# One ordering change in a fused S4 convolution + SwiGLU/LoRA kernel: a weight piece and two raw input groups in other places of the load queue, and half of an adapter table split in another place

### Which function is being tuned?

```python
# x: (128, 32, 512) f32; length, adapter: (128,) int
# stage 0: a 512-tap causal convolution for each of the 32 channels, with a skip and a length mask
K = 2 * Re(einsum('hn,hnl->hl', Ct, exp(dtA * arange(512))))      # kernels from the S4 parameters
y = causal_conv(x, K) + x * D                                      # (B, 32, 512)
x = x + y * (arange(512) < length[:, None, None])
# stage 1: SwiGLU with a rank-16 adapter for each sequence, 512 -> 1376 -> 512
gate = x @ W_gate.T + 0.5 * (x @ A_gate[ad].T) @ B_gate[ad].T
up   = x @ W_up.T   + 0.5 * (x @ A_up[ad].T)   @ B_up[ad].T
act  = silu(gate) * up
x = x + act @ W_down.T + 0.5 * (act @ A_down[ad].T) @ B_down[ad].T
```

### What does the change do?

Raw x_r is kept as four separate views of `stage`: groups 0 and 1 lie in the half that block 0 of split B will fill, groups 2 and 3 in the other half. ScalarE therefore splits block 0 after two x_r groups are used, ahead of the first convolution group's sums, and VectorE makes its low parts after the first and the second group. In the queue, weight piece 1 goes ahead of the first strips, x_r group 2 between the first and second strips, and x_r group 3 ahead of the third strips. The pair copies of block 0 wait for block 0's split alone.

```diff
@@ -164,7 +164,9 @@
 
         kd_zeros = tf[0:2 * NHG].rearrange("p q n -> p (q n)").bitcast(F16)[:, 0:(P - 1) * HG]
 
-        xr_raw = stage[:, 0:2 * XR].bitcast(F32)
+        XQ = 2 * XR // NHG
+        xr_at = (0, XQ, 4 * FF, 4 * FF + XQ)
+        xr_raw = [stage[:, a:a + XQ].bitcast(F32) for a in xr_at]
         b_dense = stage[:, :].rearrange("p (s e f) -> p s e f", s=2, e=2)
         ad_rows = stage[:, 0:4 * FF].bitcast(F32).rearrange("p (i n) -> p i n", i=2)
         bd_raw = stage[:, 4 * FF:4 * FF + 2 * NGRP * NL].bitcast(F32).rearrange("p (q n) -> p q n", q=NGRP)
@@ -577,7 +579,7 @@
                 dve.wait_ge(s_xrh, q + 1)
                 heads = slice(q * HG, (q + 1) * HG)
                 v.scalar_tensor_tensor(xr_l[:, heads].rearrange("p h n -> p (h n)"),
-                                       xr_raw[:, q * XR // NHG:(q + 1) * XR // NHG], S_X,
+                                       xr_raw[q], S_X,
                                        xr_h[:, heads].rearrange("p h n -> p (h n)"),
                                        ALU.mult, ALU.subtract).then_inc(s_xrl, 1)
 
@@ -650,20 +652,20 @@
             w_low(0)
             conv_add(0)
             x1_low(0)
+            b_low(0, 0)
             w_low(1)
             xr_low(2)
             conv_add(1)
             x1_low(1)
+            b_low(0, 1)
             xr_low(3)
-            b_low(0, 0)
             conv_add(2)
-            b_low(0, 1)
+            b_low(1, 0)
             x1_low(2)
+            b_low(1, 1)
             w_low(2)
             conv_add(3)
-            b_low(1, 0)
             x1_low(3)
-            b_low(1, 1)
             w_low(3)
             for jq in range(2):
                 pair_b_low(jq)
@@ -746,7 +748,7 @@
 
             def xr_high(q):
 
-                raw = xr_raw[:, q * XR // NHG:(q + 1) * XR // NHG]
+                raw = xr_raw[q]
                 act_e.wait_ge(s_xr[q], 16)
                 s.activation(xr_h[:, q * HG:(q + 1) * HG].rearrange("p h n -> p (h n)"), raw, ACT.Copy,
                              scale=S_X).then_inc(s_xrh, 1)
@@ -814,6 +816,7 @@
 
             def b_high(i):
                 act_e.wait_ge(s_gb[i], 16)
+                act_e.wait_ge(s_xrl, 2 * (i + 1))
                 s.activation(b_dense[:, i, 0], b_raw[i], ACT.Copy, scale=S_W).then_inc(s_bh, 1)
 
             def conv_low(g):
@@ -828,6 +831,7 @@
                 act_e.wait_ge(s_x1, g + 1)
                 s.activation(group_xs(g, 0), group_x1(g), ACT.Copy, scale=S_X).then_inc(s_xh, 1)
 
+            b_high(0)
             conv_low(0)
             x1_high(0)
             w_high(1)
@@ -835,8 +839,6 @@
             conv_low(1)
             x1_high(1)
             xr_high(3)
-            act_e.wait_ge(s_xrl, NHG)
-            b_high(0)
             b_high(1)
             conv_low(2)
             x1_high(2)
@@ -1124,7 +1126,7 @@
 
             def xr_load(q):
                 n = XR // NHG
-                sp.dma_start(xr_raw[:, q * n:(q + 1) * n], xr[:, q * n:(q + 1) * n]).then_inc(s_xr[q], 16)
+                sp.dma_start(xr_raw[q], xr[:, q * n:(q + 1) * n]).then_inc(s_xr[q], 16)
 
             xr_load(0)
             sp.wait_ge(s_zero, 2)
@@ -1139,6 +1141,7 @@
             sp.wait_ge(s_kl, 1)
             kernel_store(sp, 0)
             x_load(0)
+            w_load(1)
             sp.wait_ge(s_kz, 16)
 
             def strips_in(g):
@@ -1146,12 +1149,11 @@
                 strip_load(sp, g)
 
             strips_in(0)
+            xr_load(2)
             strips_in(1)
-            w_load(1)
-            xr_load(2)
             x_load(1)
+            xr_load(3)
             strips_in(2)
-            xr_load(3)
             x_load(2)
             sp.wait_ge(s_kw[NHG - 1], 16)
             sp.wait_ge(s_y, 1)
@@ -1171,13 +1173,14 @@
             high, low = ((0, 0), (32, 0)), ((64, 1),)
             sp.wait_ge(s_k, NHG)
             w_load(3)
-            sp.wait_ge(s_bh, 2)
+            sp.wait_ge(s_bh, 1)
             for jq in range(4):
                 pair_b(0, jq, high)
             w_load(4)
             sp.wait_ge(s_bl, 2)
             for jq in range(4):
                 pair_b(0, jq, low)
+            sp.wait_ge(s_bh, 2)
             for jq in range(4):
                 pair_b(1, jq, high)
             for i in range(EARLY, len(PIECES)):
```

### What did one profiled run look like?

One profiled execution on the slowest core, in us unless ns is written; L12 is line 12 of the kernel. 1 busy time (PEld: TensorE's weight loads), 2 busy tenths in 40 slices (PEclk: granted clock), 3 DMA queues, 4 the chain that ended last, 5 costly groups with the idle time before them and its releaser, 6 DMA issues.

```text
span 174.9 us, 3393 instructions; the slowest of 8 cores (170.7 to 174.9 us)
## 1 busy us (share of the span) xinstructions
PE 139.5 (80%) x1449; PEld 102.6 (59%) x1449; DVE 98.5 (56%) x203; ACT 64.4 (37%) x98; POOL 12.9 (7%) x18
## 2 busy tenths in 40 slices
PE   0000966979459499989299999999999999999994
PEld 0000955879459499985064457474656944554993
DVE  3698777986814679949057677735598300030400
ACT  3059352815227453045064666442774200010000
POOL 2550000000000000000068000000000000000000
PEclk9999998896965999999969999999999999999999
DMA  4889958599999999999999995600000000000320
GB/s 71 231 324 345 321 126 243 150 304 116 289 196 250 306 159 195 208 216 219 257 312 271 291 344 181 198 3 0 0 4 0 0 4 0 0 0 0 115 98 30
DMA packets 7694, 27.88 MB, mean 159 GB/s; under 512 B 1272, under 2 KB 1920, under 8 KB 6912
## 3 DMA queue, kind: packets, MB, share of 16 engines
q1 hardware_dynamic: 6352, 21.30, 47.5%
q0 software_dynamic: 1184, 6.32, 11.1%
q10 hardware_dynamic: 144, 0.05, 0.1%
HBM read 23.02 MB, written 1.13 MB: 138 GB/s over the span
## 4 chain that ended last, share of the span: by engine, by line
PE 49%; DMA 24%; DVE 10%; SPq 10%; ACT 4%; issue 3%; DVEq 0%
PE ps L941 22%; PE ps L1071 16%; DMA stage<-xr 10%; DMA bp<-stage 8%; SPq L1168 7%; DMA kd<-khl_raw 3%; PE ps L972 3%; PE ps L1041 3%; PE ps L1060 3%; DMA ints_sb<-ints 2%; PE ps L1079 2%; ACT stage L817 1%; DVE bp L520 1%; DVE bp L492 1%; ACT early L751 1%
## 5 line engine op out<-in xcount | busy, mean ns | idle before, releaser
L941 PE MATMUL ps<-xs,wgu 128*128 128x512 f16 (+1 forms) x192 | 44.0, 384 | 0.0
L941 PEld LDWEIGHTS ps<-xs,wgu 128*128 128x128 f16 (+1 forms) x192 | 19.1, 102 | 20.9 <-issue 1.3
L1071 PE MATMUL ps<-early,wd 128*128 128x512 f16 (+3 forms) x165 | 29.6, 336 | 0.0
L1071 PEld LDWEIGHTS ps<-early,wd 128*128 128x128 f16 (+1 forms) x165 | 15.9, 98 | 11.4
L891 PE MATMUL ps<-bp 128*16 128x32 f32 x64 | 3.0, 206 | 21.3 <-DVE bp L562 21.3
L956 PE MATMUL ps<-xs,wgu 128*128 128x128 f16 x288 | 17.5, 223 | 0.6 <-issue 0.6
L956 PEld LDWEIGHTS ps<-xs,wgu 128*128 128x128 f16 x288 | 16.9, 100 | 0.0
L924 PE MATMUL ps<-early 128*128 128x128 f16 (+1 forms) x192 | 12.9, 232 | 3.3 <-DMA early<-kd 3.3
L891 PEld LDWEIGHTS ps<-bp 128*16 128x16 f32 x64 | 2.4, 105 | 21.8 <-DVE bp L562 21.7
L924 PEld LDWEIGHTS ps<-early 128*128 128x128 f16 x192 | 12.6, 159 | 3.5 <-issue 3.5
L713 DVE SCALAR_TENSOR_TENSOR early<-ps,early 128x512 f32<-128x512 f32 (+1 forms) x11 | 7.5, 686 | 11.5 <-ACT early L864 11.5
(11 more groups left out here) (136 smaller groups left out, 201.1 us busy)
## 6 DMA issues: line engine op xcount, KB each, us to landing
wraw<-wall SPq DMA_DIRECT2D x9, 512.0 KB, 8.8
early<-kd SPq DMA_DIRECT2D x3, 1152.0 KB, 7.2
bp<-stage SPq DMA_DIRECT2D x20, 172.0 KB, 9.0
stage<-xr SPq DMA_DIRECT2D x4, 512.0 KB, 8.9
chain<-wall SPq DMA_DIRECT2D x3, 512.0 KB
khl_raw<-wall SPq DMA_DIRECT2D x3, 512.0 KB
ad_hl<-kd SPq DMA_DIRECT2D x1, 1152.0 KB, 16.1
x<-xa SPq DMA_DIRECT2D x4, 256.0 KB, 15.3
```

The costliest lines, as they stand in the source:

```text
L941: last = mm(o, wgu[:, m % NGU, we, c:c + f], xs_k[xe][:, :, k], start=(k == 0 and we == 0 and xe == 0), stop=False)
L1071: mm(ps[:, bank or DOWN_BANK[k], cols], wd[0:kf, we, w], act[0:kf, m, ae, cols], start=(m == 0 and we == 0 and ae == 0), stop=False)
```

### How long did it take before?

| what | value |
|---|---|
| median of 3 executions | 176.79 us (174.62 to 181.06) |
| the profiled execution's own time | 176.7 us |
| its span, the slowest core (core 5) | 174.9 us |
| spans of the eight cores | 170.7 to 174.9 us |
| busy share of PE / DVE / ACT | 80% / 56% / 37% |
| chain that ended last, by engine | PE 49%, DMA 24%, DVE 10%, SPq 10%, ACT 4% |
| load and copy queue of SyncE | 21.30 MB, 47.5% of the 16 DMA engines' time over the span |

### Faster or slower?

Change in run time: +1.4%.

The changed kernel takes 179.25 us against 177.38 us for the kernel before (medians of 10 executions each), a ratio of 1.0144 with a 95% interval of 1.0076 to 1.0212: slower by 1.4%.

What follows compares the result with a forecast made beforehand. One transfer queue was taken as the limit where the change acts; filling its hole was the only term counted, 2.0 us, from 176.8 to 174.8 us, with a range of 171.8 to 177.6 us.

Steps and rivals of the forecast that it cites:

- The queue is the limit and has a hole to fill: Transfer queue, 30.0 to 32.5 us: weight piece 1 and x_r group 2 fill its near-idle stretch, gaining about 2 us.
- The second convolution starts 1.3 us later: Second strips start some 1.3 us later behind the moved loads, delaying the second convolution by about as much.
- The copies of B stand in a full queue, and splitting B sooner does not land them sooner: Pair copies up to 87.3 us, 14.64 us of the chain: an earlier split itself gains nothing.
- From 87 us on TensorE runs nearly without waits: From 87 us to the end: what the pair copies gain, 2.0 us in the sum, reaches the end.
- The strongest way to the other side: Kernel stores, competing with 1 MB of loads, land about 3 us later; strips and end move back: 178.5 us.
- ScalarE's earlier split of B as no cost: Block 0's split, half of 4.89 us, falls mostly into ScalarE's 2.66 us idle before 37.44 us; nothing counted.

### Why was the prediction wrong?

The prediction was 174.8 us, with 171.8 to 177.6 us as its range; it came out at 179.25 us, 1.4% slower than before instead of 1.1% faster.

The main cause: B's first half is split early, so its copies are issued at 46 us instead of 59 us, ahead of the time at which the transfer engines can take them. They and the loads behind them stand 15.6 us in the queue instead of 7.0 us, and TensorE's own instructions, which come in blocks through the same 16 transfer engines, come late. TensorE stopped in mid-group for 26.5 us summed over the eight cores before the first adapter matmuls, against 1.8 us before the change. With everything of the change kept and only the copies issued at 56 us again, the stops were 4.0 us, the adapter matmuls started at 78.7 us instead of 83.4 us, and the kernel took 173.77 us, a ratio of 0.9815 (0.9652 to 0.9978) to the kernel before. On that chip two kernels with early copies, one with the old load order and one with VectorE's old order, started them at 82.2 and 82.3 us, and their mean core took 172.8 and 172.3 us, against 169.2 us with late copies. (The mean core is the span averaged over the eight cores; the kernel's time is that of the slowest.)

Point by point:

- The queue is the limit and has a hole to fill, worth 2.0 us: right in kind, but the gain is not shown at the end. The transfers of 24 to 44 us ran at 226 GB/s instead of 196 (mean of the cores). With the new load order alone the last convolution started 1.8 us and the adapter matmuls 1.9 us earlier than in the trace of the kernel before, which was not taken beside it. That kernel took 175.41 us, a ratio of 0.9924 (0.9594 to 1.0254), and its mean core 170.8 us, where that of the kernel before took 170.3 us on the same chip.
- The second convolution starts 1.3 us later: right in kind, too small. It starts at 42.6 us (mean of the cores) instead of 39.7 us, 2.9 us later. This costs nothing further on, since the last convolution still starts 1.1 us earlier than before.
- The copies of B stand in a full queue, and splitting B sooner does not land them sooner: this is the step that failed. As far as it goes it is nearly right: the last copy, issued 9.6 us earlier, landed at 83.2 us instead of 84.0 us (means of the cores). But the forecast put the cost of issuing them early at nothing. In core 7 the long run of gate and up matmuls started at 61.7 us in the changed kernel and at 61.6 us in the kernel with late copies, with the same transfer rate of about 200 GB/s around it. With early copies TensorE then stopped for 3.40 and 2.09 us, with late ones for 0.38 us. The price of a deep queue is paid by whoever else needs the transfer engines, and TensorE's instruction fetch needs them.
- From 87 us on TensorE runs nearly without waits, so what is gained by the adapter matmuls reaches the end: right for the mean core. From their start to the end it took 90.5 us before, 90.1 us after the change and 90.7 us with late copies. But the gain was a loss here, 83.4 us instead of 81.8 us. The later start also delayed the split of the fifth weight piece, whose buffer the next loads need (it began at 85.5 us in the slowest core after, at 82.0 us before), and the transfer engines were 10% busy there from 84 to 88 us; no trace shows that this stretch cost time. TensorE also stood still in that core for some 2 us in pieces between 90 and 96 us, and what made these pieces is open.
- The strongest way to the other side was that the kernel stores would land about 3 us later. They did not: the second strips, which wait for one of them, were issued at 32.0 us in the mean of the cores, against 32.1 us before. The sign was foreseen as possible, by a cause that did not occur.
- ScalarE's earlier split of B as no cost: not contradicted by itself, but it is what lets the copies go early. VectorE's order is not what makes the stops: with its low parts of B put back to their old place they stayed at 30.5 us.

How far the stops explain the loss: of the 4.7 us between the adapter starts of the changed kernel and of that with late copies, the stops are 2.8 us a core (26.5 less 4.0, by eight), the start of the last convolution 1.2 us, longer waits for VectorE 0.2 us, and 0.5 us is TensorE's own work taking longer, as it ran partly at 1.2 GHz in three cores of the changed kernel and in one of the other. In one of the three the long run of 113 matmuls took 7.79 us, where 6.47 us is usual. With the copies issued early but bounded in number, so that they stood 4.4 us in the queue, the stops fell to 4.6 us, the adapter start to 80.4 us, and the mean core took 170.7 us, against 174.3 us for the changed kernel on the same chip. So it is the depth of the queue, and not the early issue as such, that makes the stops. The kernel still took 178.13 us (1.0125, 0.9938 to 1.0313), since its slowest core waited again after the adapter matmuls had begun and then ran partly at 1.2 GHz; for part of these waits the releaser is not known.

Why a deep queue delays a transfer from another queue was not measured. The Trainium skill, "DMA: Bandwidth & Descriptors", section "Queues, rings and completion order", says that a transfer engine takes turns between its queues, a packet at a time. By that rule the instructions would wait for one packet of the other queue, whatever stands behind it; here, in core 7, a block came 8.2 us after TensorE had entered the one before it where the copies stood 15.3 us in the queue, and 4.5 us after where they stood 7.1 us, so the measured wait grew with the queue.

### What carries over to other kernels?

A transfer that is issued early into a full queue lands hardly sooner (here 0.8 us for 9.6 us), and it is not free: hold it back until the queue can take it. Look for stops of TensorE that the profile puts down to "issue", a constant number of instructions apart, and compare them with the landings of the instruction queue; here 113 matmuls of 128 columns with their weight loads took 6.47 us, so a block of 256 instructions is used up in about 7 us (an estimate from that), and a fetch that takes longer is a stall. Test a reordering of loads and an earlier consumer apart: here the new load order with late copies gave a ratio of 0.9815, and the early copies turned it into 1.0144. Where the time is that of the slowest of eight cores, look at the mean core too: it showed the effect of the bounded queue, 3.6 us, that the slowest core hid.

### What did the runs show of the hardware?

- TensorE's instructions share the transfer engines with the data. In the slowest core a block came between 84.3 and 86 us where the queue had run nearly dry, at most 2.7 us after TensorE had entered the block before it (83.31 us); where the queue was deep, 11 to 12 us passed (from 60.4 us to between 71.2 and 72.8 us). The next block came only after TensorE had entered the one before it: entered at 74.24 us, the next came between 80.6 and 82 us, and TensorE, which had stopped before 74.24 us, stopped again before 83.31 us.
- Over the eight traces here, of seven kernels, the stops went with the copies' median time in the queue: 4.4 to 7.0 us gave 0.2 to 4.6 us of stops over the eight cores, 13.2 to 17.7 us gave 26.2 to 30.5 us.
- A stop can cost more than itself. In core 5 of the changed kernel 55 matmuls took 5.95 us after a stop of 3.12 us, where other cores needed 3.25 us; the granted clock was 0.50 from 74 to 76 us and 0.80 in the mean from 74 to 84 us, so TensorE ran at 1.2 GHz instead of 2.4 for part of it. It need not be so: core 7 stopped for 3.40 us, and its 55 matmuls took 3.25 us. Timeline and windows of core 5:

```profile
72.19 5.95 PE L958 MATMUL ps<-xs,wgu 128*128 128x128 f16 x55 [3.12 <-issue]
```

```profile
74.00:76.00 2.00, 2.00 (x21) 2.00 (x20) 0.00 (x0) 0.23 (x1) 0.00 (x0) 0.50 0.99 198
74.00:84.00 10.00, 10.00 (x122) 8.94 (x121) 2.91 (x7) 3.32 (x6) 0.00 (x0) 0.80 0.99 277
```
